# Second attention: the body of the engines' loop covers fourteen batches in place of two

## The edit

The helper `pair_loop` takes the number of pairs in a turn. The five engines of the second attention now call it with 7 in place of the default 1: the loop makes two turns of seven pairs (fourteen batches) in place of fourteen turns of one pair. The first and the last pair stand outside the loop, as before. The order of the work of each engine, its tiles, its semaphores and its transfers stay.

```diff
 LAG1 = 2
+UNROLL1 = 7
 DIVIDE = 10
...
-            pair_loop(sp, body)
+            pair_loop(sp, body, UNROLL1)
...
-            pair_loop(pe, body)
+            pair_loop(pe, body, UNROLL1)
...
-            pair_loop(a, body)
+            pair_loop(a, body, UNROLL1)
...
-            pair_loop(v, body)
+            pair_loop(v, body, UNROLL1)
...
-            pair_loop(g, body)
+            pair_loop(g, body, UNROLL1)
```

## What the kernel has to compute

```python
# 32 batches, 56 text rows, 1500 context rows of 128, 16 heads
x = x + jnp.tanh(g_xattn[1]) * _L1_xattn_ref(_layernorm(x, axis=-1), ctx_1024, mask, Wq, Wk, Wv, Wo)
...
scores = jnp.einsum('bhtd,bhsd->bhts', q, k) / scale
scores = jnp.where(mask, scores, -jnp.inf)
attn = jax.nn.softmax(scores, axis=-1)
out = jnp.einsum('bhts,bhsd->bhtd', attn, v)
return out.transpose(0, 2, 1, 3).reshape(B, T_text, N_HEADS * HEAD_DIM) @ Wo
```

## Baseline

| what | value |
|---|---|
| time, median of 3 runs | 3493.61 us (3493.1 to 3496.86) |
| the profiled execution: time, span | 3498.72 us, 3497.0 us |
| its mean granted TensorE clock | 0.939 |
| TensorE matmul, busy in the span | 2966.4 us (85%), 34164 instructions |
| VectorE, busy | 2307.3 us (66%) |
| ScalarE, busy | 2066.7 us (59%) |
| GpSimd, busy | 1276.8 us (37%) |
| traffic of the two instruction queues | 4.67 MB and 0.66 MB, 0.6% and 0.1% of the DMA engines' span |

### One profiled run, no edit

How to read it: one execution, slowest core, us unless ns; L and a number is a source line. 1 busy time by engine, 2 the same in 40 slices (tenths; PEclk the granted TensorE clock), 3 DMA queues, 4 the chain that set the end, 5 groups by cost and what they waited for, 6 DMA issues and landing times. The chain is left out here.

```text
span 3497.0 us, 87994 instructions
## 1 busy us (share of the span) xinstructions
PE 2966.4 (85%) x34164; PEld 2101.3 (60%) x34164; DVE 2307.3 (66%) x3329; ACT 2066.7 (59%) x2759; POOL 1276.8 (37%) x706
## 2 busy tenths in 40 slices
PE   3599999999999999743498989998998999999666
PEld 1266666666666666532346667666776676667555
DVE  6367666666667676588757777766776677777401
ACT  1377777777777777522346666656665666666210
POOL 6122222222232222223305555544554555555111
PEclk9799999999999999966699999999999999999778
DMA  1333333333333333210132111111111111110233
GB/s 36 77 78 79 81 79 78 82 76 75 74 79 80 83 76 82 67 53 0 30 161 83 48 43 43 40 40 47 46 46 47 47 46 47 47 47 15 70 122 127
DMA packets 138151, 225.45 MB, mean 64 GB/s; under 512 B 22391, under 2 KB 98968, under 8 KB 136505
## 3 DMA queue, kind: packets, MB, share of 16 engines
q1 hardware_dynamic: 135257, 215.00, 21.6%
q0 software_dynamic: 2528, 5.12, 0.5%
HBM read 119.59 MB, written 22.21 MB: 41 GB/s over the span
## 5 line engine op out<-in xcount | busy, mean ns | idle before, releaser
L2232 POOL TENSOR_TENSOR probs_lo<-probs,probs_hi 125x896 f16<-125x896 f32 x384 | 734.7, 1913 | 795.1 <-ACT probs_hi L2066 795.1
L2060 ACT ACTIVATE probs<-shifted,mask_bias 125x896 f32<-125x896 f32 x384 | 400.1, 1042 | 540.5 <-DVE shifted L2107 534.5
L1043 DVE TENSOR_REDUCE maxima<-psum 112x1 f32<-112x496 f32 (+1 forms) x1024 | 510.2, 545 | 169.6 <-PE psum L822 165.8
L1967 PE MATMUL psum<-rows_hi,probs_hi 125*128 125x129 f16 x2688 | 486.7, 223 | 18.1 <-POOL probs_lo L2232 11.3
L1147 POOL TENSOR_TENSOR kc<-kc,krs 128x1536 f32<-128x1536 f32 x64 | 220.4, 3443 | 745.8 <-ACT krs L980 745.8
L2107 DVE TENSOR_TENSOR shifted<-psum,shift 125x896 f32<-125x896 f32 x384 | 417.6, 1087 | 110.8 <-PE psum L1952 110.4
L1971 PE MATMUL psum<-rows_hi,probs_lo 125*128 125x129 f16 x2688 | 485.4, 223 | 0.0
L1969 PE MATMUL psum<-rows_lo,probs_hi 125*128 125x128 f16 x2688 | 484.6, 222 | 0.0
L2154 DVE CUSTOM_DVE_ANT_0 masked<-psum,bias_row 128x1500 bf16<-128x1500 f32 x224 | 385.3, 1720 | 146.1 <-PE psum L1924 136.3
L996 ACT ACTIVATE probs<-psum 124x896 f32<-124x896 f32 x384 | 355.2, 925 | 134.4 <-PE psum L808 134.4
L2066 ACT ACTIVATE probs_hi<-shifted,mask_bias 125x896 f16<-125x896 f32 x384 | 394.3, 1027 | 0.0
(11 more groups left out here) (370 smaller groups left out, 5480.2 us busy)
## 6 DMA issues: line engine op xcount, KB each, us to landing
key_stack<-key_hi SPq DMA_DIRECT2D x512, 96.0 KB
key_stack<-key_lo SPq DMA_DIRECT2D x256, 96.0 KB
rows<-in_ctx_dram SPq DMA_DIRECT2D x32, 750.0 KB
bias_row<-bias_scratch SPq DMA_DIRECT2D x32, 750.0 KB, 4.0
rows_raw<-in_ctx_dram SPq DMA_DIRECT2D x96, 248.0 KB
w<-in_L_ffn_w_dram SPq DMA_DIRECT2D x16, 1024.0 KB, 7.8
q_hi_scratch<-q_stage_hi SPq DMA_DIRECT2D x4, 1792.0 KB, 5.7
q_lo_scratch<-q_stage_lo SPq DMA_DIRECT2D x4, 1792.0 KB, 10.2
```

Of the source, the lines that this page charges most:

```text
L1043: last = v.tensor_reduce(k.maxima[:, m, c:c + 1], k.bank(maxima_bank(m, b), (0, TT), hi - lo, lo), AX.X, ALU.max)
L1967: pe.matmul(dst[:, t // 3, at:at + DC + 1], p_hi, rows_hi, start=(j == 0 and t % 3 == 0), stop=False, skip_group_check=True)
L2060: a.activation(k.probs[j % 2][0:CH1, :, :].rearrange("p h c -> p (h c)"), src, ACT.Exp, bias=bias, scale=SCALE1 / (UP * UP)).then_inc(p_do ...
L2232: g.tensor_tensor(k.probs_lo[j % 3][:, :], k.probs[j % 2][0:CH1, :, :].rearrange("p h c -> p (h c)"), k.probs_hi[j % 3][:, :], ALU.subtrac ...
```

## On the chip

New time over old: 0.9896, so faster.

The kernel takes 3455.03 us (median of four runs, 3454.71 to 3456.05) against 3494.57 us before (four runs, 3493.1 to 3496.86). The ratio is 0.9896, 95% interval 0.9878 to 0.9915: faster by 1.0%, 39.5 us. The profiled execution of after took 3454.71 us, that of before 3498.72 us.

What follows compares the result with a forecast made beforehand. TensorE was taken to bound the second attention. Thirteen jumps at 51.8 us, less 4.0 for the one kept, save 47.8: 3493.6 to 3445.8 us, forecast 3447 us with a little for new stops, range 3440 to 3459.

Steps and rivals of the forecast that it cites:

- TensorE bounds the stage: Second attention, a batch of pair 1: TensorE busy 36.39 of 38.60 us, VectorE 31.57, ScalarE 27.55.
- its stops at the jumps go straight into the time: Jumps to the loop's start, second attention: TensorE idle 34.7 us in 11 stops ahead of the scores, longest 4.3 us.
- the clock adds to it: First batch of pair 2, behind a jump: 43.10 us at clock 0.96, against 38.60 us at 1.00 in pair 1.
- 47.8 us forecast: Second attention's loop: thirteen jumps cost 51.8 us; less 4.0 us for the one that stays, 47.8 us saved.
- The one jump that stays: Jump between pairs 7 and 8, put at 4.0 us, the mean of the thirteen.
- the step that took the cost of a jump from one profiled execution and subtracted it from the median: Whole kernel: 47.8 us, from transfers marking batch ends, taken off 3493.6 us, giving 3445.8 us.
- The way to the other side: Longer loop body: program delivery stops TensorE twice per pair, 28 stops, 112 us, time about 3558 us; chance of slower 0.03.

## Looking back

### Why the prediction came out right, and which term was mis-sized

The main cause is settled. In the second attention TensorE's loop jumped back thirteen times, and at ten of these jumps in the profiled execution it stood for about 3 to 4 us while its own program was fetched again: each of the ten turns behind such a stop moved nine packets of 16 KB of program, each of the three behind a free jump none. The change removes twelve of the thirteen. With the long body on TensorE alone the kernel took 3451.05 us against 3489.59 us of the kernel before beside it, 38.5 us less; with the long body on the four other engines alone it took 3488.32 us, no difference. That the fetch and not the jump is the cost: fourteen added jumps over a few instructions left the time where it was (3452.9 against 3451.05 us), and a body with 28% of its matmuls left out passed all thirteen jumps without a stop, with one packet of program in 1090 us where the kernel before moved 87 in 1140 us.

The direction and the mechanism were right. The prediction said that TensorE bounds the stage, that its stops at the jumps go straight into the time, and that the clock adds to it. Why a jump stops it, the prediction left open. The stretch of the fourteen pairs fell from 1266.5 to 1220.9 us, 24.1 us of it idle time of TensorE and 21.5 us matmuls that no longer run at the lower clock.

The saving was mis-sized, 47.8 us forecast and 39.5 us measured. In the loop itself the forecast was close: 45.6 us in the trace. Three parts make up the rest.

- The one jump that stays was put at 4.0 us, the mean over all thirteen. The jumps of the kernel before were of two kinds, three free and ten that cost 4.0 to 6.0 us each. The one that stays was a stop, and its batch took 44.60 us against 39.04 us, 5.6 us more. The loop as a whole missed the forecast by 2.1 us, most of it this.
- Outside the loop the profiled execution after was 1.6 us slower than before, nearly all of it ahead of the loop (it begins at 1912.99 us in place of 1911.47 us).
- The largest part is the step that took the cost of a jump from one profiled execution and subtracted it from the median. The profiled execution of before took 3498.72 us, 4.2 us above the median of 3494.57 us, that of after 0.3 us below its median: 4.5 us. The kernel with the jumps scatters much more than the one without: beside the experiments fifteen executions of the kernel before lie between 3470.39 and 3507.91 us, four of the version without any loop on TensorE between 3443.39 and 3447.27 us. One execution tells the cost of the jumps only to within this scatter. The prediction's range, 3440 to 3459 us, had no term for it; its upper side stood for new stops, which did not come, and that it took in the scatter is luck.

The way to the other side, new stops inside the longer body, did not happen: the version without any jump on TensorE has no idle time put down to issue ahead of the scores, in a body of fourteen pairs.

The Trainium skill, "Runtime: NRT & Kernel Launch", section "Instruction fetch mechanics", says that a taken branch whose target isn't in the window that the engine holds forces a fetch before it can go on. The trace agrees: three packets at a jump that stopped, no packet at those that did not. The page gives that window as two pages of 16 KiB, and the store of TensorE as 128 KiB. The measurement decides against the first for TensorE: the shorter body, an estimated 4.7 packets of 16 KB (6.5 for the whole one, from 85 packets for 13.1 pairs after the change, times 0.72, the share of the matmuls that is left), ran from 1990 to 3080 us with one packet fetched. By the second figure eight such packets would be held, an estimate. That fits the body of 4.7 packets (all jumps free) and the body of two pairs, an estimated 13 packets (none of 6 free), but by size alone the body of 6.5 would fit in as well, and ten of its thirteen jumps stopped. No run shows why.

### What to carry to other kernels

Look in the profile for stops put down to "issue" at a loop's jump, and set them beside the instruction queue: a jump costs where its target has to be fetched, and here only on the engine with the longest body (some 774 matmuls in a pair on TensorE, 70 instructions on VectorE), which was also the bound. There are two ways out, fewer turns (the change) or a shorter body (all jumps free with 28% of the matmuls left out). For the size of such a gain, take several executions: with the loop the time scatters, and a single profile may lie off the median, here by 4.2 us.

### What the runs showed that was not expected

- A loop of one pair on TensorE sometimes runs with no program fetched for two whole turns (2457 to 2632 us in the profile of before) and then goes back to 9 packets for a turn. The jump at 2632 us stopped although no program had been fetched since 2457 us, so no fetch in between can have displaced the start of the body. What decides it was not found; that the start is "still held" at a free jump is argued from the missing packets, not seen.
- A stop at a jump costs more than its own length, up to 7.1 us for one of 4.70 us (46.17 us for a batch against 39.03 us, with the long bodies on the other four engines alone). Behind a stop of 4.27 us in the kernel before, the granted clock was 0.50 from 2095 to 2100 us, its 1.2 GHz level; behind the 4.54 us stop after the change the same matmul took 0.58 us in place of 0.35 us. In the loop of before nearly half of the loss, 21.5 of 45.6 us, was clock and not idle time.
- The jumps of VectorE, ScalarE, GpSimd and SyncE cost nothing that could be measured (ratio 0.9992, 0.9962 to 1.0022, with twelve of each taken away), although TensorE waits for VectorE ahead of many scores. Their instruction queue moved 42 packets fewer with the loops (81 against 123).
